# A transformer layer on eight cores: the first two token blocks share each projection weight, the second weight's sums move into the projections, and attention gets a ring of six key parts and a third sine buffer

**Profiler page.** One profiled execution on the slowest core, in us unless ns is written; L12 is line 12 of the kernel. 1 busy time (PEld: TensorE's weight loads), 2 busy tenths in 40 slices (PEclk: granted clock), 3 DMA queues, 4 the chain that ended last, 5 costly groups with the idle time before them and its releaser, 6 DMA issues.

```text
span 3029.4 us, 49962 instructions; the slowest of 8 cores (3013.7 to 3029.4 us)
## 1 busy us (share of the span) xinstructions
PE 2847.1 (94%) x17995; PEld 1431.6 (47%) x18080; DVE 2030.1 (67%) x1851; ACT 1667.5 (55%) x2000; POOL 237.1 (8%) x158
## 2 busy tenths in 40 slices
PE   3899999997999999999999999999999999999999
PEld 1344444443545555555555555544444444444444
DVE  5766668885989899899999999887741321321321
ACT  5644434445989899899999999843310310310310
POOL 0032113321000000000000000063000000000000
PEclk9789999998999999999999999999999999999999
DMA  7357887755222221212010101156531221221200
GB/s 247 112 163 204 236 230 221 220 164 123 64 64 64 64 64 47 71 46 49 24 50 22 50 22 41 31 182 195 163 109 42 71 83 42 70 84 42 70 28 28
DMA packets 185757, 295.36 MB, mean 97 GB/s; under 512 B 14240, under 2 KB 121760, under 8 KB 184880
## 3 DMA queue, kind: packets, MB, share of 16 engines
q1 hardware_dynamic: 185520, 292.16, 32.3%
HBM read 219.75 MB, written 72.36 MB: 96 GB/s over the span
## 4 chain that ended last, share of the span: by engine, by line
PE 57%; DVE 17%; ACT 8%; DMA 6%; issue 5%; DVEq 4%; SPq 2%; POOL 0%; ACTq 0%; POOLq 0%
PE psa L833 15%; DVE LO L1087 12%; PE psa L707 10%; PE psa L697 8%; PE psa L806 7%; PE psa L805 6%; ACT SIN L1316 6%; PE psa L673 3%; PE psa L675 3%; PE psa L666 2%; PE psa L668 2%; DMA NATP<-wproj 1%; DMA v_d<-VHL 1%; DVEq L985 1%; PE psa L811 1%
## 5 line engine op out<-in xcount | busy, mean ns | idle before, releaser
L1087 DVE TENSOR_TENSOR LO<-SIN 128x3072 bf16<-128x3072 f32 x342 | 1133.8, 3350 | 99.2 <-ACT SIN L1316 81.0
L1316 ACT ACTIVATE SIN<-psa,wk 128x1024 f32<-128x1024 f32 x1024 | 1064.6, 1114 | 102.7 <-DVE LO L1087 72.7
L697 PE MATMUL psa<-QS,KS 128*64 128x512 f16 x4096 | 548.5, 382 | 84.4 <-ACT SIN L1316 70.0
L707 PE MATMUL psa<-SIN,VS 128*64 128x512 bf16 x4096 | 534.4, 391 | 0.0
L833 PE MATMUL psa<-TPJb,R 128*128 128x512 bf16 x1883 | 417.7, 379 | 1.9
L697 PEld LDWEIGHTS psa<-QS,KS 128*64 128x64 f16 x4096 | 244.8, 109 | 324.7 <-issue 215.7
L806 PE MATMUL psa<-X2T,TFC 128*128 128x512 bf16 x1021 | 386.6, 379 | 3.0 <-DVE RT L1156 0.6
L805 PE MATMUL psa<-X2T,TFC 128*128 128x512 bf16 x982 | 372.0, 379 | 0.7 <-DMA TFC<-tfc_d 0.5
L707 PEld LDWEIGHTS psa<-SIN,VS 128*64 128x64 bf16 x4096 | 277.8, 109 | 183.9 <-issue 5.2
L673 PE MATMUL psa<-XP,W 128*128 128x512 f16 x768 | 306.1, 399 | 9.4 <-DVE W L945 9.0
L675 PE MATMUL psa<-XP,W 128*128 128x512 f16 x768 | 306.1, 399 | 0.0
(11 more groups left out here) (128 smaller groups left out, 2385.8 us busy)
## 6 DMA issues: line engine op xcount, KB each, us to landing
TFC<-tfc_d SPq DMA_DIRECT2D x32, 1024.0 KB, 5.5
NAT<-wfc SPq DMA_DIRECT2D x32, 512.0 KB, 5.6
k_d<-HL SPq DMA_DIRECT2D x64, 256.0 KB, 4.1
v_d<-VHL SPq DMA_DIRECT2D x32, 512.0 KB, 5.9
TC<-wfcT SPq DMA_DIRECT2D x64, 256.0 KB, 4.6
KS<-k_d SPq DMA_DIRECT2D x64, 256.0 KB, 4.7
VS<-v_d SPq DMA_DIRECT2D x32, 512.0 KB, 6.3
NATP<-wproj SPq DMA_DIRECT2D x32, 512.0 KB, 8.1
```

What stands on the lines that cost most here:

```text
L697: last = pe.matmul(PS[2 * (s % 3) + hh][half * 64:(half + 1) * 64, :], lhsT=KS[pc % 2][:, c:c + 64], rhs=QS[u % 2][:, hh * 512:(hh + 1) * ...
L707: return pe.matmul(PS[6 + u % 2][hh * 64:(hh + 1) * 64, :], lhsT=v_st(u // 4 % 2, kt, 1 if i == 1 else 0, hh), rhs=rhs, start=(kt == 0 and ...
L1087: ve.tensor_tensor(LO[g % 2][:, 0:n], SIN[g % 2][:, 0:n], sin_hi(g, 0, n), ALU.subtract).then_inc(s_lo, 1)
L1316: ac.activation(out=SIN[s // 3 % 2][:, (s % 3) * 1024:(s % 3 + 1) * 1024], in_=PSA[:, (s % 3) * 1024:(s % 3 + 1) * 1024], func=AF.Sin, sca ...
```

**Old kernel.**

| what | us or share |
|---|---|
| time, median of 3 (lowest to highest) | 3036.07 (3031.64 to 3041.96) |
| the profiled execution: its time, its span (slowest core) | 3031.16, 3029.4 |
| span of the cores | 3013.7 to 3029.4 |
| mean granted TensorE clock of the cores | 0.973 to 0.981 |
| busy share of the span: PE, DVE, ACT, POOL | 94%, 67%, 55%, 8% |
| chain that ended last: PE, DVE, ACT, DMA | 57%, 17%, 8%, 6% |

**Computes.**

```python
def attn(x, Wq, bq, Wk, bk, Wv, bv, Wo, bo):   # 16 heads of 64
    Q, K, V = proj(Wq, bq), proj(Wk, bk), proj(Wv, bv)
    logits = einsum('bhqd,bhkd->bhqk', Q, K) / 8
    out = einsum('bhqk,bhkd->bhqd', sin(30.0 * logits), V)
    return einsum('bsd,ed->bse', out, Wo) + bo

def bitlinear(x, w):
    scale = clip(mean(abs(w), axis=1, keepdims=True), 1e-5, None)
    return x @ (clip(round(w / scale), -1, 1) * scale).T

def ffn(x, fast_b, w_fc, w_proj, u, v, gate):
    h = bitlinear(x, w_fc) + gate * (x @ v.T @ fast_b.T @ u.T)
    r = maximum(h, 0.0)
    return bitlinear(r * r, w_proj)

# x: (4, 4096, 1024) float32
x = x + attn(layernorm(x), ...)
x = x + ffn(layernorm(x), ...)
```

**Modification.**

1. The projections' groups come in another order. Before, block 0 had its queries, keys and values, then block 1. Now: queries of blocks 0 and 1, keys of block 0, values of block 0, keys and values of block 1; the blocks from 2 on are as before. The layernorm of block 1 starts before the first group, its token tiles have buffers of their own (seven `XTOK0`), and its loads are issued between those of the first and the second weight. The weight maxima, the conversions and the tasks on `w_fc` get new slots.
2. The 32 magnitude sums of `w_proj` (`abs_sum_p`, one 128x1024 piece each) run on ScalarE in the projections' loop, with one buffer. The loads of 512 KB each move with them.
3. In attention, keys and values sit in a ring of six parts of 1024 keys instead of two sets of four parts. A part is loaded once its slot is free, two of them ahead in the middle of the pair before.
4. The sines have three buffers of 12 KB instead of two, and ScalarE waits for the low part of three groups back instead of two. VectorE's results (`LO`) still have two.
5. The two first loads of `TFC` come after the attention loop.

The diff, cut to its core:

```diff
-def g0(b):
-    return 24 * b if b < 4 else 96 + 16 * (b - 4)
+
+GROUPS = [(b, kind, j) for kind, b in (("q", 0), ("q", 1), ("k", 0), ("v", 0), ("k", 1), ("v", 1))
+          for j in range(8)]
+GROUPS += [(b, kind, j) for b in range(2, 8) for kind in ("qkv" if b < 4 else "kv") for j in range(8)]
+VCOUNT = [sum(kind == "v" for b, kind, j in GROUPS[:g]) for g in range(NG + 1)]
+FIRST_OF = [[g for g in range(NG) if GROUPS[g][0] == b][0] for b in range(8)]
+END_OF = [[g for g in range(NG) if GROUPS[g][0] == b][-1] + 1 for b in range(8)]
 
 
 def group(g):
-    if g < 96:
-        b, r = g // 24, g % 24
-        return (b, "q", r) if r < 8 else (b, "k", r - 8) if r < 16 else (b, "v", r - 16)
-    b, r = 4 + (g - 96) // 16, (g - 96) % 16
-    return (b, "k", r) if r < 8 else (b, "v", r - 8)
+    return GROUPS[g]
 
 
 def qk_before(g):
-    if g < 96:
-        return 16 * (g // 24) + min(g % 24, 16)
-    return 64 + 8 * ((g - 96) // 16) + min((g - 96) % 16, 8)
+    return g - VCOUNT[g]
 
 
 def v_before(g):
-    return g - qk_before(g)
+    return VCOUNT[g]
 
 
 def ln_slot(b):
-    return 9 if b == 1 else g0(b - 1) - 3
+    return 29 if b == 2 else FIRST_OF[b - 1] - 3
 
 
 def nat_slot(n):
-    return 11 + 4 * n
+    return 17 + 15 * n // 4
+
...
+    return nat_slot(n) + 2
 
...
 
 
...
 
-CONV = {0: (8, 12), 1: (12, 16), 5: (16, 20), 6: (20, 24)}
-CONV.update({7 + q: (24 + 3 * q, 27 + 3 * q) for q in range(8)})
-CONV.update({100 + 3 * q: (48 + q, 49 + q) for q in range(16)})
-WABS = {1: (1, 0), 2: (1, 1), 4: (2, 0), 5: (2, 1)}
-WSC = {4: 1, 7: 2, 97: 3}
-MAXROWS = {5: 1, 8: 2, 101: 3}
+CONV = {0: [8, 9, 10, 11], 1: [12, 13, 14, 15]}
+for q in range(32):
+    CONV.setdefault(8 + 3 * q // 7, []).append(16 + q)
+for q in range(16):
+    CONV[105 + 3 * q] = [48 + q]
+
+
+WABS = {1: (1, 0), 2: (1, 2), 3: (1, 4), 4: (1, 6), 6: (2, 0), 7: (2, 2), 8: (2, 4), 9: (2, 6)}
+WALL = {5: 1, 10: 2, 100: 3}
+MAXROWS = {10: 1, 15: 2, 107: 3}
+WSC = {7: 1, 13: 2, 104: 3}
...
-    XTOK = ring("XTOK", 155648, 2, 1024, F32, 4)
+    XTOK = at("XTOK", 155648, [128, 1024], F32)
+    NATP = at("NATP", 159744, [128, 1024], F32)
...
-    XTOK0 = ring("XTOK0_", 65536, 2, 1024, F32, 4)
+    XTOK0 = ring("XTOK0_", 65536, 7, 1024, F32, 4)
...
-    KS = [at(f"KS{s}", 32768 + 32768 * s, [128, 8192], F16) for s in range(2)]
-    VS = [at(f"VS{s}", 49152 + 32768 * s, [128, 8192], BF16) for s in range(2)]
-    QS = ring("QS", 98304, 2, 1024, F16, 2)
-    SIN = ring("SIN", 102400, 2, 3072, F32, 4)
-    LO = ring("LO", 126976, 2, 3072, BF16, 2)
-    TA = at("TA", 139264, [128, 512], F32)
+
+    KS = [at(f"KS{c}", 32768 + 8192 * c, [128, 2048], F16) for c in range(6)]
+    VS = [at(f"VS{c}", 36864 + 8192 * c, [128, 2048], BF16) for c in range(6)]
+    SIN = ring("SIN", 81920, 3, 3072, F32, 4)
+    LO = ring("LO", 118784, 2, 3072, BF16, 2)
+    QS = ring("QS", 131072, 2, 1024, F16, 2)
+    TA = at("TA", 135168, [128, 512], F32)
     O = at("O", 143360, [128, 32768], F16)
-    NATP = ring("NATP", 200704, 2, 1024, F32, 4)
...
+    def k_st(pc, kt, hh, half):
+        c = hh * 1024 + kt % 8 * 128 + half * 64
+        return KS[(4 * pc + kt // 8) % 6][:, c:c + 64]
...
             def load_xtok(b, t):
                 n = 4 * b + t
-                if n >= 4:
-                    sp.wait_ge(s_xtfree, n - 1)
                 r = (b % 4) * 512 + t * 128
-                buf, done = (XTOK0, s_xtok0) if n in (2, 3) else (XTOK, s_xtok)
-                sp.dma_start(out=buf[n % 2], in_=x_h[b // 4][r:r + 128, :]).then_inc(done[n % 2], 16)
+                if 1 <= n < 8:
+                    buf, done = XTOK0[n - 1], s_xtok0[n - 1]
+                else:
+                    buf, done = XTOK, s_xtok
+                    if n >= 8:
+                        sp.wait_ge(s_xtfree, n)
+                sp.dma_start(out=buf, in_=x_h[b // 4][r:r + 128, :]).then_inc(done, 16)
 
...
+
+            def load_natp(n):
+                if n > 0:
+                    sp.wait_ge(s_absp, n)
+                r, c = n // 4, n % 4
+                sp.dma_start(out=NATP, in_=wpj_h[r * 128:(r + 1) * 128, c * 1024:(c + 1) * 1024]
+                             ).then_inc(s_natp, 16)
...
             def load_k(pc, p):
-                s = pc % 2
+                c = 4 * pc + p
+                if c >= 6:
+                    q, r = (c - 6) // 4, (c - 6) % 4
+                    sp.wait_ge(s_pv, 128 * q + 96 + 8 * (r + 1))
...
-            load_w(0)
+            for p in range(4):
+                load_w(0, p)
+            for t in range(4):
+                load_xtok(1, t)
+            load_xT(1, 0)
             sp.dma_start(out=BV, in_=bv_h).then_inc(s_bv, 16)
             sp.dma_start(out=NAT[0:16, :], in_=v_h).then_inc(s_v, 16)
-            load_w(1)
-            load_w(2)
+            load_xT(1, 1)
+            for p in range(4):
+                load_w(1, p)
+            sp.wait_ge(s_xtfree, 8)
+            for p in range(4):
+                load_w(2, p)
             for i in range(NG + 4):
-                for b in range(1, 8):
+                for b in range(2, 8):
                     s0 = ln_slot(b)
-                    if i == max(s0 - 12, 0):
-                        load_xtok(b, 0)
-                        load_xtok(b, 1)
+                    for t in range(4):
+                        if i == s0 - 16 + 3 * t:
+                            load_xtok(b, t)
                     if i == s0 - 6:
-                        load_xtok(b, 2)
-                        load_xtok(b, 3)
...
-                if i == 82:
-                    sp.wait_ge(s_mm, 80)
-                    load_w(3)
+                for p in range(4):
+                    if i == 82 + 4 * p:
+                        sp.wait_ge(s_mm, 80)
+                        load_w(3, p)
...
                 for n in range(32):
                     if i == nat_slot(n) - 3:
                         load_nat(n)
+                    if i == natp_slot(n) - 3:
+                        load_natp(n)
...
-            def load_natp(n):
-                if n >= 2:
-                    sp.wait_ge(s_absp, n - 1)
-                r, c = n // 4, n % 4
-                sp.dma_start(out=NATP[n % 2], in_=wpj_h[r * 128:(r + 1) * 128, c * 1024:(c + 1) * 1024]
-                             ).then_inc(s_natp[n % 2], 16)
-
             load_q(1)
             for u in range(32):
                 pc, qt = u // 4, u % 4
                 if 1 <= u < 31:
                     load_q(u + 1)
-                if pc < 7:
-                    if qt == 0 and pc >= 1:
-                        sp.wait_ge(s_pv, 128 * pc)
-                    load_k(pc + 1, qt)
-                    load_v(pc + 1, qt)
-                if u < 16:
-                    load_natp(2 * u)
-                    load_natp(2 * u + 1)
-                if u == 17:
+                if qt == 3 and pc < 7:
+                    for p in (2, 3):
+                        load_k(pc + 1, p)
+                        load_v(pc + 1, p)
+                if qt == 0 and pc < 7:
+                    for p in (0, 1):
+                        load_k(pc + 1, p)
+                        load_v(pc + 1, p)
+                if u == 1:
                     sp.wait_ge(s_rp, 1)
...
             load_xb(2)
-            load_tfc(0)
-            load_tfc(1)
             sp.wait_ge(s_pv, 1024)
             sp.dma_start(out=BO, in_=bo_h).then_inc(s_bo, 16)
             load_pr(PR1)
             load_pj(0)
             load_pj(1)
+            load_tfc(0)
+            load_tfc(1)
...
             def max_rows(i):
                 pe.wait_ge(s_mx, i + 1)
+                if i == 1:
+                    pe.wait_ge(s_fv, 1)
...
                 if k == 0:
-                    pe.wait_ge(s_fv, 1)
+                    pe.wait_ge(s_wsc, 3)
...
             max_rows(0)
+            stats_rows(1)
             for g in range(NG):
                 b, kind, j = group(g)
-                if g == 10:
+                if g == 3:
                     pe.wait_ge(s_v, 16)
-                    pe.wait_ge(s_wsc, 3)
+                    pe.wait_ge(s_wsc, 1)
...
                 if qt == 0 and kt % 8 == 0:
-                    pe.wait_ge(s_kv[pc % 2][kt // 8], 48 * (pc // 2 + 1))
+                    c = 4 * pc + kt // 8
+                    pe.wait_ge(s_kv[c % 6], 48 * (c // 6 + 1))
...
                 ln_mul(0, dc)
                 if dc > 0:
                     ln_x2(0, dc - 1)
+            ln_x2(0, 7)
+            for t in range(4):
+                bn_tile(1, t)
             w_max_all(0)
-            ln_x2(0, 7)
             w_scales(0)
+            ln_rows(1)
             for c in range(8):
                 conv(c)
             for i in range(NG):
@@ -1044,21 +1074,28 @@
                     evict_v(i)
                 if i > 0 and group(i - 1)[1] != "v":
                     qk_low(i - 1)
-                for c in range(*CONV.get(i, (0, 0))):
+                for c in CONV.get(i, ()):
                     conv(c)
                 if i in WSC:
```

(121 more changed lines are left out.)

3 lines of the change are left out of this document (2 added, 1 removed).

**Outcome.** The edit saved 2.8% of the run time.

| what | before | after |
|---|---|---|
| time, median of 4 (lowest to highest), us | 3033.86 (3030.48 to 3041.96) | 2960.96 (2929.95 to 3084.04) |
| ratio, with 95% interval | | 0.9722 (0.9644 to 0.9799) |
| the profiled execution: its time, its span | 3031.16, 3029.4 | 2960.05, 2958.5 |
| attention, first score matmul to last value matmul, median core | 1245.4 | 1164.6 |
| start of attention, median core (lowest to highest) | 711.8 (708.1 to 716.4) | 703.4 (681.5 to 720.4) |

The kernel is 73 us faster by the medians. On the median core of the profiled execution 81 us came out of attention, 8 us out of the projections, and 4 us were given back in the last stage.

The account below looks back on a forecast made before the run. VectorE was taken to bound an attention step at about 1.14 us, TensorE close at 1.13. 3036 - 40 (sums) - 15 (third buffer) - 10 (start) = 2971, said as 2975 us for a lower clock; range 2948 to 3006.

Parts of the forecast that it names:

- The sums: Attention's first 512 steps: moving the 32 sums into the projections brings the late pace, 0.08 us a step, some 40 us.
- The third buffer: Attention loop: a third sine buffer takes 1.17 towards 1.14 us a step, at most 30 us, 15 estimated.
- The floor: Attention step: VectorE bounds it, low part 1.12 us, about 1.14 with its other work; TensorE needs 1.13.
- The starting pace: Attention's late stretch without the sums: 280 / 240 = 1.17 us a step, from which the third buffer's gain was counted.
- The discount to one half: Attention: 15 of at most 30 us counted, because score buffers in PSUM still couple the three engines.
- The start: Start of the projections: later key and value groups give about 22 us, less 7 and 5 of new waits, net 10.
- the first maximum: Start of the projections: it now stands behind four statistics tiles of block 1, about 7 us on.
- the later maxima: Start of the projections: TensorE's idle time for the third (9.7 us) and second (some 4.5 us) weight's maximum goes.
- converted weights: Start of the projections: TensorE's 9.0 us idle for them goes, given by later key and value groups.
- The 16 MB of added loads in the projections I take as nothing: Projections: the added loads, like the groups' other spacing, were counted as costing nothing.
- The clock: Denser matmuls may be granted a lower clock, as 0.97 in attention's first stretch shows: 2975 said instead of 2971 us.

**Why the prediction was right, and where its terms were off.**

**The main cause.** The kernel gained 73 us (3033.9 to 2961.0 us), and the attention loop alone gained 81 (1245.4 to 1164.6 on the median core). The largest part is the third sine buffer: with ScalarE again waiting for the low part of two groups back, and all else changed, attention took 1204.7 us, 40.1 more. With the magnitude sums put back into attention as well it took 1233.9, another 29.2. The remaining 11.5 us come nearly all from the order of the loads: with the sums' loads ahead of 1 MB of keys and values instead of behind it, and nothing else touched, the kernel before took 1234.5 us in attention, 10.9 less.

**The sums: 40 us forecast, right.** The forecast set the early half's pace (1.24 us a step, with the sums) beside the late half's (1.17) and took the 0.08 us difference for 512 steps. What was tied to the sums in the attention loop came to 29.2 + 10.9 = 40.1 us. Reading one stage against a like stretch without the suspect gave the size; it could not tell the operation from the late load.

**The third buffer: 15 us forecast, at most 30; it gave 40.** This was the term mis-sized. The forecast had VectorE as what bounds a step, at about 1.14 us with its other work, took 1.17 as the pace to start from, and halved the difference. The floor's size was right: attention now takes 1164.6 / 1024 = 1.137 us a step. The starting pace, read as 1.17 from one late stretch, was 1.176 over the whole loop with the wait of two groups and the sums away. So one stretch and two rounded numbers made 0.03 out of 0.039 us, times 1024. The discount to one half, for the score buffers in PSUM, was wrong: the loop came down to the floor all the same. The engine at the floor was wrong too. On core 6, from 730 to 1840 us, the chain of work that ended last goes for 33% through VectorE's low parts and for 48% through TensorE's matmuls with the wait of two groups; in the changed kernel it goes for 91% through TensorE and through no low part. The page of the changed kernel, core 2, has for the whole span (before: PE 57%, DVE 17%):

```profile
PE 79%; DMA 5%; DVE 4%; ACT 4%; DVEq 4%; issue 3%; SPq 1%; POOL 0%; ACTq 0%; POOLq 0%
```

The timelines of core 6 show it, one group of three steps after another (start us, us, what, with the idle time and its releaser in brackets). With the wait on two groups back:

```profile
1297.78 13.44 DVE L1124 TENSOR_TENSOR LO<-SIN 128x3072 bf16<-128x3072 f32 x4
...
1301.24 3.13 ACT L1360 ACTIVATE SIN<-psa,wk 128x1024 f32<-128x1024 f32 x3 [0.29 <-DVE LO L1124]
...
1304.57 3.13 ACT L1360 ACTIVATE SIN<-psa,wk 128x1024 f32<-128x1024 f32 x3 [0.20 <-DVE LO L1124]
...
1307.99 1.12 ACT L1360 ACTIVATE SIN<-psa,wk 128x1024 f32<-128x1024 f32 x1 [0.29 <-DVE LO L1124]
```

And the changed kernel:

```profile
1297.95 13.16 DVE L1124 TENSOR_TENSOR LO<-SIN 128x3072 bf16<-128x3072 f32 x4
...
1300.69 3.12 ACT L1360 ACTIVATE SIN<-psa,wk 128x1024 f32<-128x1024 f32 x3 [0.18 <-PE psa L724]
...
1303.99 3.12 ACT L1360 ACTIVATE SIN<-psa,wk 128x1024 f32<-128x1024 f32 x3 [0.18 <-PE psa L724]
...
1307.29 1.12 ACT L1360 ACTIVATE SIN<-psa,wk 128x1024 f32<-128x1024 f32 x1 [0.18 <-PE psa L724]
```

Three sines take 3.12 us, a low part 3.35. With the wait on two groups back ScalarE stands idle 0.20 to 0.29 us before each group, until VectorE has ended the low part of two groups back. That closes a loop over two groups: sines, low part, and sines again into the same place, 6.75 us from start to start (1301.24 to 1307.99). Of these, 3.13 are the sines, 3.35 the low part, and 0.27 the handing over from one engine to the other and back. It makes 3.375 us a group. With three buffers the same loop spans three groups and no longer binds: the groups follow at 3.30 us, each released by a score matmul, and TensorE's 30 matmuls of a group take these 3.30 us (score matmuls start at 1299.92 and at 1303.22). Four low parts take 13.16 instead of 13.44 us; one begins 3.27 us after another, (13.16 - 3.35) / 3. The difference, 0.075 us a group in 341 groups, would be 26 us of the 40, an estimate from this one stretch. Another 12.5 us are VectorE's waits for sines, 39.7 us before and 27.2 after in the rows below; one falls about once in 32 steps, after ScalarE has written out a finished tile. The waits over the whole loop tell the same (us, times, longest), first with the wait on two groups back, then changed:

```profile
ACT SIN L1360 <- DVE LO L1124: 76.4, 161, 1.0
DVE LO L1124 <- ACT SIN L1360: 39.7, 34, 6.1
PE psa L724 <- ACT SIN L1360: 35.3, 85, 1.1
```

```profile
ACT SIN L1360 <- PE psa L724: 59.0, 292, 0.6
...
DVE LO L1124 <- ACT SIN L1360: 27.2, 32, 6.1
PE psa L724 <- ACT SIN L1360: 20.7, 43, 0.9
```

76.4 us in 161 waits of ScalarE for VectorE became 59.0 us of short waits for TensorE. That wait costs nothing here, for ScalarE's 3.12 us for a group is the shortest of the three. With the sums back in attention but three buffers, TensorE's and VectorE's waits for the sine stay high:

```profile
ACT SIN L1359 <- PE psa L725: 57.7, 265, 1.7
DVE LO L1123 <- ACT SIN L1359: 47.1, 49, 2.2
PE psa L725 <- ACT SIN L1359: 43.3, 82, 1.6
```

So the third buffer did not absorb the sums, as one could have hoped. A likely reason, not tried: ScalarE may run a group ahead with its sines, but the scores that it needs come from three PSUM slots, which TensorE refills only behind it.

The Trainium skill (ScalarE: Activation LUTs, What ACT_TABLE_LOAD costs) has 186 ns + 0.833 ns an element for an activation, 93 ns more for a pointer operand, and 93 ns of overlap back to back. By these figures a sine of 1024 elements would take 1132 ns, and 1039 ns in a row, an estimate. The trace has 1113 ns for one, 2% less, and (3.12 - 1.11) / 2 = 1.00 us for one in a row, 4% less.

**The start: 10 us off forecast, net; the new order gave 20.** The wait for the first maximum grew by 1.9 us, and the first projection matmul came 3.6 us later (47.64 to 51.27 us on core 2), where 7 were forecast. Waits for the later maxima fell from 14.1 to 1.8 us, as forecast; the 9.0 us for converted weights did not go (9.4 in the same stretch). With the sums and the two-group wait put back, so that of the projections only the order is new, attention started 20 us earlier than before on cores with one low stretch each (692.1 against 711.8). TensorE's busy time from 50 us on was the same there, 611 to 615 us; its waits fell from 47 to 30 us. The order was worth twice the forecast.

**"The 16 MB of added loads in the projections I take as nothing": wrong.** The loads cost 12 us alone (with the sums on ScalarE left out, attention started at 706.3 us, against 694.5 with loads and sums in attention), and 17 us with the sums, on cores without a low stretch (688.4 against 671.8). So of the 29 us that attention gained by the move, some 17 went back in the projections, where DMA was already 0.7 busy. The rest does not show in the whole time: with the sums back in attention and all else changed, the kernel took 0.9757 (0.9679 to 0.9836) of the time of the kernel before, the changed kernel 0.9722 (0.9644 to 0.9799).

**The clock.** A lower clock was forecast to take a few us, from attention. The opposite came: attention is granted 0.99 in its first stretch, where it had 0.97, and 1.00 after that, though its matmuls are denser. The loss is in the projections and differs from core to core. The slowest core, 2, in the changed kernel:

```profile
core 2: us, PE busy (x) PEld busy (x) DVE busy (x) ACT busy (x) POOL busy (x), PEclk, DMA share, GB/s
175.00:350.00 175.00, 175.00 (x709) 77.83 (x707) 105.51 (x174) 81.25 (x135) 44.53 (x34) 0.83 0.82 237
350.00:450.00 100.00, 97.96 (x477) 47.46 (x475) 60.55 (x103) 44.25 (x74) 21.20 (x16) 1.00 0.89 248
450.00:600.00 150.00, 148.23 (x591) 65.73 (x592) 124.23 (x194) 71.43 (x120) 47.26 (x35) 0.81 0.92 254
800.00:1800.00 1000.00, 981.37 (x8836) 583.57 (x8832) 981.62 (x324) 946.41 (x940) 0.00 (x0) 1.00 0.13 36
```

And core 6 in the same execution:

```profile
175.00:350.00 175.00, 175.00 (x847) 84.27 (x846) 119.83 (x190) 92.67 (x157) 57.50 (x43) 1.00 0.93 268
...
450.00:600.00 150.00, 134.69 (x638) 63.55 (x639) 129.42 (x209) 80.88 (x135) 46.32 (x34) 0.99 0.81 239
```

In 175 to 350 us core 2 did 709 matmuls where core 6 did 847. Attention began at 720.4 us on core 2 and at 681.5 us on core 6, and the kernel's time is that of the slowest core. Before, in the profiled execution, all eight cores were at 0.75 to 0.82 from 100 to 250 us and at 0.97 or more after that in the projections, and they ended together. The times now spread with the clocks, from 2930 us (clocks 0.986 to 0.993) to 2962 (0.974 to 0.991), and the slowest core gained 71 us (3029.4 to 2958.5) where core 6, without a low stretch, gained 103 (3013.7 to 2910.6). What sets off such a stretch was not tried, and nothing shows that the moved loads do: with only the two-group wait put back, which leaves the projections as changed, two cores of eight had one stretch, and with the loads back in attention four had one. The Trainium skill (TensorE: Matmul & The Clock Gate, Seeing it yourself) knows a peak-current limit that takes a whole die to 13/16 of the clock and holds it while the load lasts. The 0.81 agrees with 13/16. The whole die does not, since here it took cores 2 and 3 twice and cores 0 and 1 not at all. Nor does it last as long as the load: the same cores ran 1000 us of attention at 1.00 with TensorE 98% busy.

**The sum.** 55 us were forecast from attention, where 81 came. 10 were forecast from the projections, where the median core gained 8 and the slowest lost 8. The last stage, taken as unchanged, lost 4: on core 0 TensorE now waits 3.9 us for the `TFC` loads where it waited 0.5. The 2975 us were 14 too high, within the range. That they were so near is in part luck: attention gave 26 us more than forecast and the new order 10 more, and the loads taken as nothing and the lower clock on the slowest core took most of that back.

**What to carry to other kernels.**

When several engines pass groups round a ring, write down the loop that the buffer count closes, with the handing over in it, and divide by the number of buffers: with two buffers (3.13 us of sines + 3.35 of low part + 0.27) / 2 = 3.375 us a group, more than any engine needs for itself (3.12, 3.27 and 3.30). With a buffer more the same loop is divided by three and stops binding, and the floor to compare with is the slowest engine's own work, to three digits, since 0.01 us a step is 10 us here. Before an operation is moved out of a busy stage, price its transfers in the stage that takes them in, and look at the queue it stands in: turning two loads in the queue gave 11 of the 40 us that were tied to the sums without moving anything.

**What the runs showed of the hardware.**

A granted clock of 0.81, between the two levels of 1.2 and 2.4 GHz, came and went in stretches of about 125 to 175 us in the projections: on all eight cores (before), on one die, or on pairs of cores of a die (cores 2 and 3 had two stretches, 4 and 5 one, the other four none, in one execution of the changed kernel). A stretch added some 25 us to TensorE's busy time in the projections (from 50 us on: about 591 us with none, 613 with one, 640 with two, in the changed kernel and the one with only the two-group wait put back). At the start of attention less of it can be left, since other waits shrink: 24 us in the version with the sums in attention (694.5 against 670.7, medians of cores 0 to 3 and 4 to 7), 27 us in the changed kernel (713.4 against 686.0), but 8 us with only the two-group wait put back (697.8 against 689.4). Attention (64-wide tiles, 98% busy) and the last stage (128x128, 797 of 800 us busy on core 2) were granted 1.00.
